# Splitting each expert's gate and up weights once on GpSimd, and the down projection as three products of split parts

### Which function is being tuned?

```python
def _L0_ffn_ref(hidden_states, w_router, gate_up_proj, down_proj, w_gate, w_up, w_down):
    E = 16; H = 256; F = 512; TOP_K = 1
    x = hidden_states.reshape(-1, h)
    logits = x @ w_router.T
    _, top_idx = jax.lax.top_k(logits, TOP_K)
    mask = jax.nn.one_hot(top_idx, E, dtype=logits.dtype).sum(axis=1)
    scores = jax.nn.sigmoid(logits) * mask
    masked_inputs = scores.T[:, :, None] * x[None, :, :]
    gate_up = jnp.einsum('eth,ehf->etf', masked_inputs, gate_up_proj)
    gate, up = jnp.split(gate_up, 2, axis=-1)
    expert_out = jnp.einsum('etf,efh->eth', up * jax.nn.silu(gate), down_proj)
    shared = jax.nn.silu(x @ w_gate.T) * (x @ w_up.T) @ w_down.T
    return (shared + expert_out.sum(axis=0)).reshape(b, s, h)
```

### What was edited?

GpSimd splits the gate and up weights of an expert once (`split_expert`), for each of the 16 experts: the high part goes to a new buffer `wgu_h` with five slots, the low part is written back over the loaded weights. TensorE reads both parts by the tile's slot number in a register. ScalarE and VectorE no longer split these weights for each tile; in their place they split, for each tile, the down weights (half the size) and the turned hidden rows, and `down` becomes 12 products of fp32r parts in place of 4 in float32. The first tile's rows are transposed inside the last chunk of the shared expert, and the first tile no longer waits for `ds_taken` ahead of its gate and up. The buffer of the shared expert's turned rows is laid out by chunk, as the slots of `wgu_h` lie over it. SyncE's counter `w_here` is gone: GpSimd waits for each load itself, and a slot is loaded again only after its old expert is split and used.

```diff
-            wgu_s = sb("wgu", [P, WS, FC, 2 * F], F32, moe)
+            wgu_s = sb("wgu", [P, WS, FC, 2 * F], F32R, moe)
...
-                wgu_h = [sb(f"wgu_h{s}", [P, FC, 2 * F], F32R, tile_bufs) for s in range(2)]
-                wgu_l = [sb(f"wgu_l{s}", [P, FC, 2 * F], F32R, tile_bufs) for s in range(2)]
+                wgu_h = sb("wgu_h", [P, WS, FC, 2 * F], F32R, tile_bufs)
...
-            def next_expert(i, s):
-
-                wait_apart(sp, "sp", w_in[(s - 2) % WS], (i + (s + WS - 2) // WS) * 32)
-                sp.sem_inc(w_here, 1)
-                done = sp.value_load(freed[0:1, bass.ds(i * WS + (s - WS), 1)], min_val=1, max_val=NT + 1)
+            def next_expert(j):
+
+                done = sp.value_load(freed[0:1, bass.ds(j - WS, 1)], min_val=1, max_val=NT + 1)
                 wait_apart(sp, "sp", de_ready, done)
-                load_expert(i * WS + s, s)
+                sp.wait_ge(expert_split, j - WS + 1)
+                load_expert(j, j % WS)
...
+            def split_expert(j):
+
+
+                s = j % WS
+                pool.wait_ge(w_in[s], 32 * (j // WS + 1))
+                if j < NCH:
+                    pool.wait_ge(us_ready, (j + 1) * FF)
+                elif j == NCH:
+                    pool.wait_ge(shl_ready, NCH * FF)
+                do(pool.tensor_copy(wgu_h[:, s], wgu_s[:, s].bitcast(F32)))
+                pool.tensor_tensor(wgu_s[:, s], wgu_s[:, s].bitcast(F32), wgu_h[:, s].bitcast(F32), ALU.subtract).then_inc(expert_split, 1)
+
+            for j in range(E):
+                split_expert(j)
+
             pool.wait_ge(filled_ready, 1)
...
-            def part_high(i, s, d, expert=None):
-
+            def weights_here(i, s, d):
+
                 t, _, _, _ = ahead(i, s, d)
-                p = (s + d) % 2
-                count, at = expert or expert_of(i, s, d)
-                wait_apart(act, "act", w_here, count)
-                if not (isinstance(t, int) and t < 2):
-                    act.wait_ge(ue_ready, t - 1)
-                act.copy(wgu_h[p][:], wgu_s[:, bass.ds(at, 1)].rearrange("p o f n -> p (o f) n")).then_inc(wh_ready, 1)
+                count = act.value_load(need[0:1, bass.ds(t, 1)], min_val=1, max_val=E)
+                wait_apart(act, "act", expert_split, count)
+                act.sem_inc(tile_here, 1)
+
+            def down_high(i, s, d):
+                t, _, _, _ = ahead(i, s, d)
+                at = act.value_load(slot[0:1, bass.ds(t, 1)], min_val=0, max_val=WS - 1)
+                act.copy(wdn_h[(s + d) % 2][:], wdn_s[:, bass.ds(at, 1)].rearrange("p o m c -> p (o m) c")).then_inc(dnh_ready, 1)
...
-            act.wait_ge(us_taken, NCH * FF + 2)
+            rows_high(0, 0, 0)
             act.wait_ge(tables_ready, 1)
-            part_high(0, 0, 0)
-            rows_high(0, 0, 0)
-            part_high(0, 0, 1)
+            weights_here(0, 0, 0)
+            act.wait_ge(us_ready, NCH * FF)
+            down_high(0, 0, 0)
             silu(0, 0, 0)
             rows_high(0, 0, 1)
-            part_high(0, 0, 2)
+            weights_here(0, 0, 1)
 
             def act_tile(i, s, left=NT):
-                if left > 3:
-                    expert = expert_of(i, s, 3)
                 take_turned(i, s)
                 if left > 1:
+                    down_high(i, s, 1)
                     silu(i, s, 1)
...
-                if left > 3:
-                    part_high(i, s, 3, expert)
+                if left > 2:
+                    weights_here(i, s, 2)
                 take_output(i, s)
...
             def gate_up(i, s, d):
                 t, _, _, _ = ahead(i, s, d)
                 p = (s + d) % 2
-                pe.wait_ge(wl_ready, t + 1)
+                at = pe.value_load(slot[0:1, bass.ds(t, 1)], min_val=0, max_val=WS - 1)
+                pe.wait_ge(tile_here, t + 1)
                 pe.wait_ge(xl_ready, t + 1)
                 for half, done in ((0, ge_ready), (1, ue_ready)):
                     cols = slice(half * F, (half + 1) * F)
                     for f in range(FC):
-                        xh, xl, wh, wl = xgT_h[p][:, f, :], xgT_l[p][:, f, :], wgu_h[p][:, f, cols], wgu_l[p][:, f, cols]
-                        for n, (a, b_) in enumerate(((xh, wh), (xh, wl), (xl, wh))):
-                            ins = mm(ps[:, 2 + 2 * p + half, :], a, b_, f == 0 and n == 0, f == FC - 1 and n == 2)
+                        for n, (x_, w) in enumerate(((xgT_h, wgu_h), (xgT_h, wgu_s), (xgT_l, wgu_h))):
+                            ins = mm(ps[:, 2 + 2 * p + half, :], x_[p][:, f, :], w[:, bass.ds(at, 1), f, cols].rearrange("p o n -> p (o n)"),
+                                     f == 0 and n == 0, f == FC - 1 and n == 2)
                     ins.then_inc(done, 1)
...
             def down(i, s):
                 t, _, _, _ = ahead(i, s, 0)
-                at = pe.value_load(slot[0:1, bass.ds(t, 1)], min_val=0, max_val=WS - 1)
-                pe.wait_ge(hT_ready, t + 1)
+                pe.wait_ge(dnl_ready, t + 1)
+                pe.wait_ge(hTl_ready, t + 1)
+                p = s % 2
                 for m in range(FF):
-                    w = wdn_s[:, bass.ds(at, 1), m, :].rearrange("p o c -> p (o c)")
-                    ins = mm(ps[:, 6 + s % 2, 0:C], hT[s % 2][:, m, :], w, m == 0, m == FF - 1)
+                    for n, (h, w) in enumerate(((hT_h, wdn_h), (hT_h, wdn_l), (hT_l, wdn_h))):
+                        ins = mm(ps[:, 6 + p, 0:C], h[p][:, m, :], w[p][:, m, :], m == 0 and n == 0, m == FF - 1 and n == 2)
                 ins.then_inc(de_ready, 1)
 
+            shared_expert(1, ranks)
+            shared_expert(2)
+            shared_expert(3, lambda: turn_tile(0, 0, 0))
+
             pe.sem_inc(de_ready, 1)
-            pe.wait_ge(ds_taken, NCH + 1)
             pe.wait_ge(tables_ready, 1)
-            turn_tile(0, 0, 0)
             gate_up(0, 0, 0)
             turn_tile(0, 0, 1)
+            pe.wait_ge(ds_taken, NCH + 1)
...
-            def part_low(i, s, d, at=None):
+            def down_low(i, s, d):
                 t, _, _, _ = ahead(i, s, d)
                 p = (s + d) % 2
-                at = slot_of(i, s, d) if at is None else at
-                wait_apart(dve, "dve", wh_ready, t + 1)
-                dve.tensor_tensor(wgu_l[p][:], wgu_s[:, bass.ds(at, 1)].rearrange("p o f n -> p (o f) n"), wgu_h[p][:].bitcast(F32),
-                                  ALU.subtract).then_inc(wl_ready, 1)
+                at = dve.value_load(slot[0:1, bass.ds(t, 1)], min_val=0, max_val=WS - 1)
+                dve.wait_ge(dnh_ready, t + 1)
+                dve.tensor_tensor(wdn_l[p][:], wdn_s[:, bass.ds(at, 1)].rearrange("p o m c -> p (o m) c"), wdn_h[p][:].bitcast(F32),
+                                  ALU.subtract).then_inc(dnl_ready, 1)
+
+            def hidden_low(i, s):
+                t, _, _, _ = ahead(i, s, 0)
+                dve.wait_ge(hT_ready, t + 1)
+                dve.tensor_tensor(hT_l[s % 2][:], ps[:, 1, :].rearrange("p (f q) -> p f q", f=FF), hT_h[s % 2][:].bitcast(F32),
+                                  ALU.subtract).then_inc(hTl_ready, 1)
...
             def dve_tile(i, s, left=NT):
-                if left > 3:
-                    at = slot_of(i, s, 3)
+                hidden_low(i, s)
                 if left > 1:
+                    down_low(i, s, 1)
                     gated(i, s, 1)
```

More of the change, by code:

```diff
@@ L262, in build @@
             xg = [sb(f"xg{s}", [P, C], F32, moe) for s in range(RS)]
-            wgu_s = sb("wgu", [P, WS, FC, 2 * F], F32, moe)
+            wgu_s = sb("wgu", [P, WS, FC, 2 * F], F32R, moe)
             wdn_s = sb("wdn", [P, WS, FF, C], F32, moe)
             with ExitStack() as shared:
-                xnT_h = sb("xnT_h", [P, FC, B * S], F32R, shared)
-                xnT_l = sb("xnT_l", [P, FC, B * S], F32R, shared)
+                xnT_hl = sb("xnT_hl", [P, NCH, 2, FC, CT], F32R, shared)
                 sgl = sb("sgl", [P, 2, CT], F32, shared)
@@ L274, in build @@
             with ExitStack() as tile_bufs:
-                wgu_h = [sb(f"wgu_h{s}", [P, FC, 2 * F], F32R, tile_bufs) for s in range(2)]
-                wgu_l = [sb(f"wgu_l{s}", [P, FC, 2 * F], F32R, tile_bufs) for s in range(2)]
+                wgu_h = sb("wgu_h", [P, WS, FC, 2 * F], F32R, tile_bufs)
+                act_s = [sb(f"act{s}", [P, F], F32, tile_bufs) for s in range(2)]
+                h_tok = [sb(f"h{s}", [P, F], F32, tile_bufs) for s in range(2)]
+                hT_h = [sb(f"hT_h{s}", [P, FF, P], F32R, tile_bufs) for s in range(2)]
+                yo = [sb(f"yo{s}", [P, C], F32, tile_bufs) for s in range(2)]
+                gap0 = sb("gap0", [P, 512], F32, tile_bufs)
                 xgT_h = [sb(f"xgT_h{s}", [P, FC, P], F32R, tile_bufs) for s in range(2)]
                 xgT_l = [sb(f"xgT_l{s}", [P, FC, P], F32R, tile_bufs) for s in range(2)]
[L279 to L282, removed]
+                gap1 = sb("gap1", [P, 480], F32, tile_bufs)
```

(81 more changed lines are left out.)

### What does the profiler show before the change?

How to read it: one execution, slowest core, us unless ns; L and a number is a source line. 1 busy time by engine, 2 the same in 40 slices (tenths; PEclk the granted TensorE clock), 3 DMA queues, 4 the chain that set the end, 5 groups by cost and what they waited for, 6 DMA issues and landing times.

```text
span 921.7 us, 16936 instructions
## 1 busy us (share of the span) xinstructions
PE 842.6 (91%) x5970; PEld 535.3 (58%) x5971; DVE 532.7 (58%) x852; ACT 479.6 (52%) x1223; POOL 308.5 (33%) x734
## 2 busy tenths in 40 slices
PE   3999999999999988699999999988789969999995
PEld 2544444444444336455574655654678858888884
DVE  5648778877887302545556555562345746666661
ACT  1322466776677762266536446441226246676762
POOL 7350223422342220975535445450003400000077
PEclk9999999999999977799999999998899989999998
DMA  8632410221120007500000000000000565687134
GB/s 233 217 104 91 163 46 28 70 71 45 30 70 4 3 1 250 173 1 2 1 1 1 1 1 1 2 1 1 1 1 35 199 230 183 228 278 264 50 104 154
DMA packets 50025, 76.87 MB, mean 83 GB/s; under 512 B 6752, under 2 KB 36512, under 8 KB 49952
## 3 DMA queue, kind: packets, MB, share of 16 engines
q1 hardware_dynamic: 36384, 58.99, 19.6%
q10 hardware_dynamic: 12032, 12.72, 4.1%
q0 software_dynamic: 1536, 4.20, 1.4%
HBM read 52.95 MB, written 22.68 MB: 82 GB/s over the span
## 4 chain that ended last, share of the span: by engine, by line
PE 73%; ACT 9%; DVE 6%; POOL 5%; issue 3%; DMA 1%; SPq 1%; ACTq 0%; DVEq 0%; POOLq 0%
PE ps L961 64%; ACT probs L768 4%; PE ps L1228 3%; POOL xn_all L680 2%; PE ps L968 2%; ACT px L821 2%; POOL expert_rows_in L671 1%; POOL x_all L687 1%; PE ps L1057 1%; PE ps L1399 1%; DVE nmx L1582 1%; DVE nmax L1514 1%; DVE stats L1443 1%; ACT osb L773 1%; DMA x_all<-x_dram 1%
## 5 line engine op out<-in xcount | busy, mean ns | idle before, releaser
L1514 DVE TENSOR_REDUCE nmax<-ps 128x2 f32<-128x1024 f32 (+1 forms) x192 | 178.2, 955 | 53.6 <-PE ps L961 49.8
L768 ACT ACTIVATE probs<-ps 128x512 f32<-128x512 f32 (+3 forms) x384 | 167.9, 490 | 76.4 <-PE ps L961 73.8
L821 ACT ACTIVATE px<-ps,nmx 128x154 f32<-128x154 f32 x256 | 96.2, 388 | 94.5 <-DVE nmx L1582 94.5
L610 POOL TENSOR_SCALAR_AFFINE_SELECT probs<-probs 128x128 f32<-128x128 f32 x256 | 73.2, 294 | 201.3 <-ACT probs L768 197.6
L651 POOL TENSOR_SCALAR px<-px,rsx 128x128 f32<-128x128 f32 x256 | 91.4, 378 | 112.4 <-DVE rsx L1598 112.1
L961 PE MATMUL ps<-probs,vp 128*32 128x256 f32 (+3 forms) x1536 | 105.9, 349 | 4.3 <-ACT osb L773 3.0
L1773 DVE TENSOR_TENSOR wgu_l<-wgu,wgu_h 128x2048 fp32r<-128x2048 f32 x31 | 71.1, 2292 | 64.2 <-ACT wgu_h L885 64.2
L961 PE MATMUL ps<-qst,kst 50*128 50x512 f32 (+3 forms) x384 | 86.8, 448 | 8.1 <-ACT probs L768 5.8
L961 PEld LDWEIGHTS ps<-qst,kst 50*128 50x128 f32 x384 | 36.6, 186 | 72.0 <-ACT probs L768 65.3
L680 POOL DMA_INDIRECT xn_all<-expert_rows_out,pos x16 | 22.9, 1432 | 157.0 <-DMA expert_rows_out<-yo 152.4
L885 ACT CAST wgu_h<-wgu 128x2048 fp32r x31 | 59.1, 1906 | 30.5 <-issue 25.0
(11 more groups left out here) (208 smaller groups left out, 1505.3 us busy)
## 6 DMA issues: line engine op xcount, KB each, us to landing
wgu<-wgu_dram SPq DMA_DIRECT2D x16, 1024.0 KB, 5.6
wdn<-wdn_dram SPq DMA_DIRECT2D x16, 512.0 KB, 6.7
qk_parts<-qp SPq DMA_DIRECT2D x8, 512.0 KB, 4.9
qst<-qk_parts SPq DMA_DIRECT2D x32, 128.0 KB, 2.6
kst<-qk_parts SPq DMA_DIRECT2D x32, 128.0 KB, 2.7
qk_parts<-qp ACTq DMA_DIRECT2D x8, 512.0 KB, 4.3
expert_rows_in<-zeros SPq DMA_DIRECT2D x31, 128.0 KB, 3.6
expert_rows_out<-yo ACTq DMA_DIRECT2D x31, 128.0 KB, 1.9
```

The costliest lines, as they stand in the source:

```text
L610: pool.affine_select(out=t, in_=t, compare_op=ALU.is_ge, fill=0.0, base=0, pattern=[[1, P]], channel_multiplier=-1).then_inc(cut_ready, 1)
L768: act.activation(probs[:, v % P_SLOTS, 0:n], ps[:, 4 + v % S_SLOTS, 0:n], ACT.Exp, scale=SELF_SCALE).then_inc(p_ready, 1)
L821: ins = act.activation(px[:, s, i, 0:SK], ps[:, bank + i % 2, i // 2 * SK:i // 2 * SK + SK], ACT.Exp, bias=nmx[:, s, i:i + 1], accum_out=s ...
L1514: dve.tensor_reduce(dst, ps[:, slot:slot + 2, 0:n], AX.X, ALU.max, negate=True).then_inc(m_taken, 1)
```

### How fast was the old version?

| | us |
|---|---|
| median of 3 runs (lowest to highest) | 929.41 (917.71 to 941.37) |
| the profiled execution's own time | 923.52 |
| its span in the trace | 921.7 |
| PE (TensorE) busy in the span | 842.6 (91%) |
| DVE (VectorE) busy | 532.7 (58%) |
| ACT (ScalarE) busy | 479.6 (52%) |
| POOL (GpSimd) busy | 308.5 (33%) |

### What did the forecast say?

TensorE, busy 840 to 860 us, was taken to bound the expert tiles. Gains of 7.5 and about 2 us at the start and 6.7 us over 23 tiles made 16, less 4 for waits: 12 net, 917 us, range 902 to 932.

### Did it help?

Run time went up by 3.0%.

The changed kernel takes 958.3 us (median of 4 runs, 945.5 to 961.37) against 928.53 us before (median of 4 runs, 917.71 to 941.37). The ratio is 1.030, 95% interval 1.0217 to 1.0383: slower, by some 30 us. Some executions of one kernel are slower than others in the stages ahead of the last scatter of rows, which came at 722.5 to 730.7 us in the profiled execution of six of the eight kernels of this document and at 752.5 and 752.6 us in two, so distances behind that point are compared too.

The account below looks back on a forecast made before the run.

Parts of the forecast that it names:

- TensorE bounds the tiles: Expert tiles: TensorE is busy for all of 840 to 860 us; taking splits off ScalarE and VectorE gives little by itself.
- The start comes 7.5 us sooner: Ahead of the first tile: transpose moved ahead and GpSimd splitting earlier let gate and up start at about 740, 7.5 us sooner.
- the slow first products speed up by 2 us: First gate and up: 12 products took 4.55 us, later ones 2.77; without the idle gap about 2 us come back.
- The down projection saves 0.29 us a tile: Each tile's down projection: float32 takes 1.73 us, twelve fp32r products about 1.44, saving 6.7 us over 23 tiles.
- GpSimd needs 6.8 us an expert, nearly level with TensorE's 7.0: GpSimd's split: 6.8 us an expert, 108 us for 16, while TensorE uses up an expert in 7.0 us.
- 4 us were put down for waits: Taken off the 16 us gain because GpSimd is nearly level and the first experts' loads still land when splitting starts.
- The way to the other side: GpSimd beside busy VectorE needs 9.5 us an expert and sets the tiles' pace: about 945 us; chance of slower 0.10.

### Why was the prediction wrong?

The prediction was 917 us with a range of 902 to 932; the kernel took 958.3, 1.030 of before (1.0217 to 1.0383). The main cause: the change makes two engines work at the same time on operations that can't run at the same time. VectorE's subtraction for the down weights has both inputs in SBUF, and GpSimd's split reads SBUF. The later of the two is held until the other ends: the 20 such subtractions of VectorE between 747 and 882 us, 16 of them beside GpSimd's split, averaged 3.41 us; with GpSimd's split left out they took 1.23 us, and in the tile at 828 us VectorE's took 4.31 us and ended 1.1 us behind GpSimd's. That is (3.41 - 1.23) x 20 = 44 us of holding; the 22 tiles from the first activation to the 23rd grew by 39.2 us. With GpSimd's split left out alone the kernel took 917.16 us, with VectorE's subtraction left out alone 920.46 us, with GpSimd's split kept and the down projection in float32 as before, which takes VectorE's subtraction away by the code itself, 917.48 us. The loss needs both partners.

A second cost hangs on it. TensorE's granted clock was 0.92 of 2.4 GHz over those 22 tiles, where it was 1.00 before and 1.00 with GpSimd's split left out, and six tiles' gate and up took 3.6 to 4.9 us from the first start to the last, 2.6 us in the others: 8.8 us more in sum. No run separates how much of that lies on the path.

The trace of the kernel before held the sign. The indirect DMA instructions by which GpSimd gathers the rows at the end took 0.94 to 0.99 us in eleven cases and 2.00 to 2.97 us in five, and each of these five starts while VectorE's subtraction for the gate and up weights runs, which has both inputs in SBUF too:

```profile
889.38 0.95 POOL L680 DMA_INDIRECT xn_all<-expert_rows_out,pos  x1 [0.30 <-issue]
890.48 2.29 DVE L1773 TENSOR_TENSOR wgu_l<-wgu,wgu_h 128x2048 fp32r<-128x2048 f32 x1 [2.55 <-ACT wgu_h L885]
890.63 2.97 POOL L680 DMA_INDIRECT xn_all<-expert_rows_out,pos  x1 [0.30 <-issue]
893.90 0.95 POOL L680 DMA_INDIRECT xn_all<-expert_rows_out,pos  x1 [0.30 <-issue]
```

With VectorE's subtraction left out, all 16 gathers took 0.95 to 1.01 us. So the stretch from the first to the last gather fell from 26.5 us to 20.0 with the change, whose subtraction is half as long, and to 19.0 with that one left out.

The Trainium skill, "SBUF — State Buffer", section "Who interferes with whom", says that a VectorE instruction with two SBUF inputs contends with a GpSimd instruction that reads SBUF, and that one with at most one SBUF input does not, unless it runs in one of VectorE's modes that use a second port. The traces agree on both: two SBUF inputs 1.23 us without GpSimd's split against 3.41 with it, one input in PSUM 0.69 us in either case.

Point by point:

- *TensorE bounds the tiles.* Right before the change (5.19 us a tile, TensorE 20.00 us busy of 20), and no longer right after it: TensorE waited 22.1 us for VectorE's gating product between 747 and 882 us, where that wait had been 0.7 us between 759 and 880.
- *The start comes 7.5 us sooner and the slow first products speed up by 2 us.* Right in kind, and 1.9 us smaller: from the last scatter to the first tile's activation it took 17.1 us where it had taken 24.7, 7.6 us less, with 9.5 us forecast for the two effects together. With GpSimd's split left out it took 15.5 us, so 1.6 of the missing 1.9 us come with the split. The changed kernel's chain of waits leads there through one of the shared expert's subtractions on VectorE, two SBUF inputs again, which took 4.04 us beside the first split and 0.69 us when free. And slow products did not vanish: the first tile's twelve took 2.5 us from the first start to the last, where they had taken 4.2, but the second tile's took 4.9 us, at a granted clock of 0.83 between 740 and 760 us; with GpSimd's split left out the second tile's took 2.6.
- *The down projection saves 0.29 us a tile.* The term was right, 1.43 us for 1.73, but not that it shortens the tile. Without splits running, the changed kernel's tiles still took 5.21 us, not 4.86. Gate and up had got a new wait: TensorE reads the slot's register just ahead of them, and ScalarE tells it that the weights are there only behind two DMA issues. Without the GpSimd split, reading the register a little earlier left the period at 5.28 us (5.34 without it), moving the signal alone gave 5.21, both together 4.88. The whole kernel took 909.6 us with the signal moved and 908.87 with both; from the last scatter to the end it was 182.7 and 174.9 us. The saving was real and was hidden behind two waits that end at nearly the same time.
- *GpSimd needs 6.8 us an expert, nearly level with TensorE's 7.0.* Its own cost was nearly right: 1.90 + 4.6 us with nobody in the way, 6.5 us for 6.8. This was the step that failed: the cost was summed from rows of operations that nothing held, as if VectorE's new subtraction beside them were free, and 4 us were put down for waits. Back to back with VectorE's subtraction between, a round was 7.53 us, and it was a round of one tile, since VectorE's held operation stands in the tile's own chain. With no contention GpSimd's pace cost next to nothing: behind the first two tiles the period was 5.34 us with the split running, and it was 5.34 us without it.
- *The way to the other side.* The prediction named GpSimd beside a busy VectorE, at 9.5 us an expert and 945 us, and gave slower a chance of 0.10. Its sum doesn't come out: the 40 us by which the last expert is split later, added to the 917 us forecast, would give 957 us and not 945. The pair was the right one, the mechanism half: GpSimd was slowed by 1 us a round, to 7.53 us and not to 9.5, while VectorE, on the critical path, was slowed by 2.2 us an operation on average and by up to 3.5 (4.74 us for 1.23). That 957 lies near the measured 958.3 would be luck: the pace of 9.5 us it stands on was not there.

### What carries over to other kernels?

Before work moves to GpSimd, list what VectorE runs beside it and from where each operation reads. Here an operation with two inputs in SBUF was held by one of GpSimd that reads SBUF, and the hold was seen as a longer busy time (3.41 us for 1.23), not as a wait. Look in the trace at hand for instructions of one form with two lengths, as the gathers of 0.95 and 2.97 us, and for what ran beside the long ones. Of two changes that are each harmless, test the pair apart: the GpSimd split alone gave 0.992 of before (0.987 to 0.996), together with the split of the down weights 1.030. And where a faster product doesn't shorten the round, look ahead of the next one for register reads and signals that the slower product had covered; here two had to move, 5.34 us a tile with neither and 4.88 with both, before the 0.3 us came out.

### What did the hardware show that was not expected?

- A VectorE operation of 512 columns with both inputs in SBUF, 0.69 us when free, took 4.04 us beside GpSimd's subtraction; the shared expert's last chunk already met it. In the changed kernel's timeline:

```profile
735.90 4.92 POOL L681 TENSOR_TENSOR wgu<-wgu,wgu_h 128x2048 fp32r<-128x2048 f32 x1
737.32 4.04 DVE L1658 TENSOR_TENSOR shT_l<-prod,shT_h 128x512 fp32r<-128x512 f32 x1 [0.25 <-DVE prod L1652]
741.41 0.39 PE L968 MATMUL ps<-wsd_h,shT_h 128*128 128x256 f32 x1 [1.14 <-DVE shT_l L1658]
```

- The hold works both ways: GpSimd's cast, 1.90 us alone, took 2.89 us where VectorE's held subtraction ran first, and two of GpSimd's final sums of four blocks took 3.86 and 3.82 us beside the last tiles' subtractions, where the two behind them took 2.79 and 2.77.
- Operands addressed through a register cost TensorE nothing by themselves: 12 products of gate and up took 2.77 us at fixed addresses and 2.77 us at addresses in a register.
